# Statistics by block, residuals added at the evictions, tables stored by chunk, count rows loaded ahead and ranks per unit, in a four-layer graph network on one core

### Which function is being tuned?

```python
edge_index = jnp.stack([src, dst])
x = _layernorm(x + _L0_gnn_ref(x, edge_attr_64, ..., edge_index), axis=-1)   # attention over edges
x = _layernorm(x + _L1_gnn_ref(x, edge_index, batch0, 64, ...), axis=-1)     # global token, sums, edge attention, ffn
x = _layernorm(x + _L2_gnn_ref(x, edge_index, edge_attr_64, ...), axis=-1)   # messages through two products
x = _layernorm(x + _L3_gnn_ref(x, src, dst, ...), axis=-1)                   # three SAGE convolutions
# inside: layer norms with gains
Xn = layernorm(X, ln1_g, ln1_b); msg = (Xn @ msg_w + msg_b)[dst]
agg = segment_sum(msg, src); X = X + relu(((1.0 + eps) * Xn + agg) @ lin_w + lin_b)
# _L3: h_neigh = segment_sum(x[src], dst) / max(deg, 1); x @ w_self + h_neigh @ w_neigh + b, batch norms between
```

### What was edited?

Its parts:

- `rank_stage`: the six address conversions run once per unit on 16 columns, behind the unit's score group, and GpSimd waits per unit.
- `slots_stage` and the second `far_ends_stage` go; the load is issued in the stage of `shares0`, the three conversions run on GpSimd beside the `ev` product.
- `Chain.norm`: one `bn_stats` per block of 128 columns (25), column arithmetic on their means and variances, then out = x * rstd - mean * rstd per block: blocks 0 to 13 by VectorE, 14 to 24 by ScalarE.
- Gains and biases of ln1, ln2 and ln3 are applied as scale and bias of ScalarE's transposed evictions in the product behind them; the factor 1 + eps is multiplied into these two columns.
- Residual additions move: 2 X + bias is prepared as the bias of `out2`, X is the bias of `We`, A + X + bias that of `ffn2`; `lin`, `bn` and `sg2_pr` add each clipped chunk into the residual (`into`). `keep1` becomes a ScalarE copy beside the global token, `res3` goes.
- The tables for the gathers are stored by chunk of four blocks within the product (`store`).
- `degree_stage` goes; its three steps stand at the head of the `end2` stage, on each engine ahead of the normalisation's own work.
- The count rows of the three neighbour sums share three buffers across stages (`CountRows`): the first three are loaded in `end2`, and each stage issues the next one's first three.
- `batch_norm_stage`: sums over blocks partly by TensorE (blocks 12 to 24 of the mean, all of the variance), centring in six pieces, squares on ScalarE.

```diff
@@ rank_stage, gpsimd
-                    s, r = n % Q, n // Q
-                    if s == 0:
-                        pool.wait_ge(rowed, r + 1)
+                    s = n % Q
+                    pool.wait_ge(rowed, n + 1)
@@ rank_stage, vector
-                        if p == 1 and (not isinstance(i, int) or i):
-                            j = i - 1
-                            dve.wait_ge(ranked, Q * i)
...
+                        for n, s, _ in group(i, p, lag=2, loops=UL):
+                            dve.wait_ge(ranked, n + 1)
+                            own = slice(16 * s, 16 * s + 16)
...
@@ Chain.norm
-        self(dve.tensor_reduce(col[:, 0, :], x[:], AX, ALU.add))
-        self(dve.tensor_scalar(col[:, 0, :], col[:, 0, :], 1.0 / D, None, ALU.mult))
-        self(dve.tensor_tensor(out[:], x[:], wide(col[:, 0, :], D, full), ALU.subtract))
-        self(dve.tensor_tensor(sq[:], out[:], out[:], ALU.mult))
-        self(dve.tensor_reduce(col[:, 1, :], sq[:], AX, ALU.add))
-        self.root(dve.tensor_scalar(col[:, 1, :], col[:, 1, :], 1.0 / D, eps, ALU.mult, ALU.add), col[:, 1, :])
-        self(dve.tensor_tensor(out[:], out[:], wide(col[:, 1, :], D, full), ALU.mult))
+        stats, mean, rstd, apart = k.stats, k.col[:, 0, :], k.col[:, 1, :], k.col[:, 2, :]
+        for b in range(NB):
+            ins = dve.bn_stats(stats[:, b, :], x[:, b, :])
+        self(ins)
+        dve.tensor_tensor(mean, stats[:, :, 1], stats[:, :, 4], ALU.add)
+        dve.tensor_tensor(rstd, stats[:, :, 2], stats[:, :, 5], ALU.add)
+        self(dve.tensor_tensor(apart, stats[:, :, 1], stats[:, :, 4], ALU.subtract))
+        self(dve.scalar_tensor_tensor(apart, apart, 0.25, apart, ALU.mult, ALU.mult))
+        self(dve.scalar_tensor_tensor(rstd, rstd, 1.0 / D, apart, ALU.mult, ALU.add))
+        self.root(dve.tensor_scalar(rstd, rstd, eps, None, ALU.add), rstd)
+        self.normed += 1
+        dve.scalar_tensor_tensor(mean, mean, -0.5, rstd, ALU.mult, ALU.mult).then_inc(self.scaled, 1)
+        dve.wait_ge(self.scaled, self.normed)
+        for b in range(NORM_CUT):
+            ins = dve.tensor_scalar(out[:, b, :], x[:, b, :], k.col[:, 1, b:b + 1], k.col[:, 0, b:b + 1], ALU.mult, ALU.add)
+        self(ins)
+        dve.wait_ge(self.shared, self.normed)
@@ node_stage
+            @block.scalar
+            def _(act):
+                if per_degree is not None:
+                    act.wait_ge(spread, 1)
+                    for h in range(0, NB * P, 1600):
+                        act.copy(per_degree[:, h:h + 1600], rows[:, h:h + 1600])
+                for n, (out, x) in enumerate(norms):
+                    act.wait_ge(variances, n + 1)
+                    act.activation(k.col[:, 1, :], k.col[:, 1, :], ACT.Sqrt).then_inc(roots, 1)
+                    act.wait_ge(scaled, n + 1)
+                    for b in range(NORM_CUT, NB):
+                        ins = act.activation(out[:, b, :], x[:, b, :], ACT.Identity, bias=k.col[:, 0, b:b + 1], scale=k.col[:, 1, b:b + 1])
+                    ins.then_inc(shared, 1)
@@ product_stage
+                    if gain is None:
+                        ins = nc.scalar.copy(xt[0:K, j % 2, :, 0:m * P], pt[0:K, j % 2, :, 0:m * P])
+                    else:
+                        ins = act.activation(xt[0:K, j % 2, :, 0:m * P], pt[0:K, j % 2, :, 0:m * P], ACT.Identity, bias=gain[1], scale=gain[0])
...
+                def add_into(j):
+                    b, m = chunks[j]
+                    if relu:
+                        dve.wait_ge(clipped, j + 1)
+                    else:
+                        dve.wait_ge(written, j + 1)
+                    dve.tensor_tensor(into[:, b:b + m, 0:width], into[:, b:b + m, 0:width], out[:, b:b + m, 0:width], ALU.add)
...
+                    for j, (b, m) in enumerate(chunks):
+                        sp.wait_ge(written, j + 1)
+                        sp.dma_start(table[b * P:(b + m) * P, :].rearrange("(b p) f -> p b f", p=P), out[:, b:b + m, lo:hi]
+                                     ).then_inc(stored, 16)
+                    sp.wait_ge(stored, 16 * len(chunks))
@@ sage_sum_stage, sync (new)
+                last = NB * counts.stages
+                for b in range(3, NB + 3):
+                    if NB * turn + b < last:
+                        if b < NB + 2:
+                            sp.wait_ge(used, b - 2)
+                        else:
+                            sp.wait_ge(ended, len(cuts))
+                        counts.load(sp, NB * turn + b)
@@ batch_norm_stage
+                pe.wait_ge(step, 1)
+                for b in range(SUM_CUT, NB):
+                    pe.matmul(pr[:, 0, 0:D], k.ones[:], x[:, b, :], start=(b == SUM_CUT), stop=False)
+                pe.wait_ge(summed, 1)
+                pe.matmul(pr[:, 0, 0:D], k.ones[:], part[:], start=False, stop=True).then_inc(spread, 1)
+                for n, (b, m) in enumerate(parts):
+                    pe.wait_ge(squared, n + 1 if n < len(parts) - 1 else n + 2)
+                    for q in range(b, b + m + (n == len(parts) - 1)):
+                        mm = pe.matmul(pr[:, 1, 0:D], k.ones[:], sq[:, q, :], start=(q == 0), stop=(q == NB - 1))
...
+                for b, m in parts + [(NB - 1, 1)]:
+                    dve.tensor_tensor(x[:, b:b + m, :], x[:, b:b + m, :], over_blocks(row[:, 0], [P, m, D]), ALU.subtract).then_inc(centred, 1)
@@ build, some of the calls
-        node_stage(k, "ln1", lambda link, dve: link.norm(k, B, X, wide2[:, :, 0:D], col, k.r["ln1g"], k.r["ln1b"]), norms=1)
-        product_stage(k, "msg", [(B, D, k.w["msg"][:])], wide2, D, k.r["msg"])
+        node_stage(k, "ln1", lambda link, dve: link.norm(k, B, X), norms=[(B, X)])
+        product_stage(k, "msg", [(B, D, k.w["msg"][:])], wide2, D, k.r["msg"], gain=(k.gains[:, 0:1], k.gains[:, 1:2]))
...
+        product_stage(k, "ffn1", [(B, D, k.w["ffn1"][:])], wide2, 2 * D, k.r["ffn1"], relu=True, early=both1,
+                      gain=(k.gains[:, 4:5], k.gains[:, 5:6]))
```

More of the change, by code:

```diff
@@ L45 @@
 NCH = 4
+NORM_CUT = 14
+SUM_CUT = 12
 WARM_UP = 48
@@ L257, in weights_in @@
     loads.append((k.r["qky"][:, D:2 * D], a["L1_gnn_Wy_b"].partition_broadcast(P)))
+    k.gains = k.sb("gains", [P, 8])
+    for n, s in enumerate(("ln1_g", "ln1_b", "ln2_g", "ln2_b", "ln3_g", "ln3_b")):
+        loads.append((k.gains[:, n:n + 1], a["L1_gnn_" + s].unsqueeze(1)))
     k.eps = k.sb("eps", [P, 1])
@@ L971, in _ @@
             @block.vector
             def _(dve):
-                if degrees is not None:
-                    for b in range(NB):
-                        dve.wait_ge(rows_in[b % 3], 16 * (b // 3 + 1))
-                        dve.tensor_reduce(degrees[:, b:b + 1], rows[:, b % 3, :], AX, ALU.add).then_inc(totalled, 1)
+                for b in range(NB):
+                    dve.wait_ge(rows_in[b % 3], 16 * (b // 3 + 1))
+                    dve.tensor_reduce(degrees[:, b:b + 1], rows[:, b % 3, :], AX, ALU.add).then_inc(totalled, 1)
@@ L1754, in global_token_stage, with node_stage, _ @@
-def global_token_stage(k):
+def node_stage(k, name, program, norms=(), load=None, per_degree=None):
+    step, variances, roots, scaled, shared, inverted, spread = (k.sem(f"{name}_{s}") for s in (
+        "step", "variances", "roots", "scaled", "shared", "inverted", "spread"))
+    with ExitStack() as c:
+        rows = None if per_degree is None else k.ps(name + "_rows", [P, 8 * 512], c)
+        with k.block() as block:
+            @block.scalar
+            def _(act):
+                if per_degree is not None:
[9 more added lines that the diff above has]
+                    ins.then_inc(shared, 1)
+            if per_degree is not None:
+                @block.tensor
+                def _(pe):
+                    pe.wait_ge(inverted, 1)
+                    for b in range(NB):
+                        mm = pe.matmul(rows[:, b * P:(b + 1) * P], k.deg[:, b:b + 1].to_broadcast([P, P]), k.ident[:], start=True, stop=True)
+                    mm.then_inc(spread, 1)
+            @block.vector
+            def _(dve):
+                if per_degree is not None:
+                    dve.reciprocal(k.deg[:], k.deg[:]).then_inc(inverted, 1)
+                program(Chain(dve, step, variances, roots, scaled, shared), dve)
+            if load is not None:
+                @block.sync
+                def _(sp):
+                    load(sp)
@@ L1770, in _ @@
                 pe.matmul(pr[:, 0:D], g[:].to_broadcast([P, P]), k.w["Wg"][:], start=True, stop=True).then_inc(spread, 1)
+            @block.scalar
+            def _(act):
+                act.wait_ge(step, 1)
+                act.copy(kept[:], k.X[:]).then_inc(copied, 1)
             @block.vector
@@ L1977, in build, with sage @@
-        sage("sg1", X, k.w["s1"], k.w["n1"], k.r["s1"], A)
+        counts = CountRows(k, count_src, 3)
+        node_stage(k, "end2", end2, norms=[(A, B), (X, B)], per_degree=k.per_degree, load=counts.first)
```

(3 more changed lines are left out.)

270 lines of the change are left out of this document (129 added, 141 removed), and 3 rows, old and new, of the table rows.

### What did one profiled run look like?

One profiled execution on the slowest core, in us unless ns is written; L12 is line 12 of the kernel. 1 busy time (PEld: TensorE's weight loads), 2 busy tenths in 40 slices (PEclk: granted clock), 3 DMA queues, 4 the chain that ended last, 5 costly groups with the idle time before them and its releaser, 6 DMA issues. The chain is left out here.

```text
span 5844.8 us, 103198 instructions
## 1 busy us (share of the span) xinstructions
PE 3986.0 (68%) x27720; PEld 3325.4 (57%) x27721; DVE 3377.1 (58%) x8132; ACT 1570.2 (27%) x4579; POOL 3320.6 (57%) x3236
## 2 busy tenths in 40 slices
PE   4333333299986666647677777755999999949875
PEld 3222222299973554524666666644888889834333
DVE  7444444388985676476677777765444444441123
ACT  2000000189971467500111111111333333210000
POOL 1777777677767887000677777731777777700000
PEclk9999855599996555578788888867999999979888
DMA  7211111222210356334322222231333333436743
GB/s 229 55 53 54 53 52 53 57 62 52 52 39 17 104 156 176 117 131 150 84 76 76 77 76 77 76 35 31 76 77 77 76 77 77 73 58 232 259 176 137
DMA packets 598217, 536.13 MB, mean 92 GB/s; under 512 B 315789, under 2 KB 531593, under 8 KB 585305
## 3 DMA queue, kind: packets, MB, share of 16 engines
q1 hardware_dynamic: 481497, 370.33, 21.0%
q0 software_dynamic: 116608, 164.52, 11.9%
HBM read 389.08 MB, written 145.44 MB: 91 GB/s over the span
## 5 line engine op out<-in xcount | busy, mean ns | idle before, releaser
L1287 POOL DMA_INDIRECT es_rows<-table_kv,es_far x832 | 816.1, 981 | 726.7 <-ACT es_far L1281 499.6
L277 POOL DMA_INDIRECT ids_by_src<-src_meta,at x782 | 932.4, 1192 | 266.9 <-issue 244.6
L1287 POOL DMA_INDIRECT ms_rows<-table_a,ms_far x832 | 814.4, 979 | 459.2 <-ACT ms_far L1281 239.8
L277 POOL DMA_INDIRECT rows_by_dst<-rk_rows,at x782 | 755.2, 966 | 350.8 <-issue 237.5
L442 PE MATMUL rk_po<-rk_rhs,rk_oht 128*128 128x200 f32 x400 | 203.1, 615 | 616.8 <-DVE rk_m L594 616.8
L886 PE MATMUL ct_slots<-ct_hot 128*128 128x128 bf16 x1408 | 356.3, 280 | 216.6 <-ACT ct_slots L901 91.1
L859 DVE TENSOR_TENSOR ct_hot<-iota_h,seg_key 128x2048 bf16<-128x2048 bf16 x176 | 396.5, 2291 | 173.3 <-PE ct_slots L887 173.3
L442 PEld LDWEIGHTS rk_po<-rk_rhs,rk_oht 128*128 128x128 f32 x400 | 102.5, 317 | 639.7 <-DVE rk_m L594 519.6
L1044 PE MATMUL es_sums<-es_rows,es_woh 128*128 128x193 f32 x1664 | 424.7, 412 | 0.3 <-DVE acc L1038 0.3
L1605 DVE TENSOR_SCALAR ms_oht<-ms_nodes,iota_col 128x512 bf16<-128x512 f32 x208 | 156.1, 751 | 382.9 <-PE ms_nodes L1051 377.0
L610 DVE TENSOR_TENSOR rk_weighed<-rk_rows,att_m 128x512 f32<-128x512 f32 x100 | 69.8, 698 | 517.0 <-DMA rk_rows<-in_edge_attr 517.0
(11 more groups left out here) (462 smaller groups left out, 9967.7 us busy)
## 6 DMA issues: line engine op xcount, KB each, us to landing
sg_gs_rows<-count_src SPq DMA_DIRECT2D x75, 1600.0 KB, 6.3
count_src<-ct_out SPq DMA_DIRECT2D x625, 64.0 KB
gs_rows<-count_dst SPq DMA_DIRECT2D x25, 1600.0 KB, 6.3
count_dst<-ct_out SPq DMA_DIRECT2D x312, 128.0 KB
rows_by_dst<-blank_row SPq DMA_DIRECT2D x1, 28288.0 KB
at_rows<-rows_by_dst SPq DMA_DIRECT2D x208, 136.0 KB
ms_feat<-rows_by_dst SPq DMA_DIRECT2D x208, 128.0 KB
rk_rows<-in_edge_attr SPq DMA_DIRECT2D x390, 64.0 KB
```

Of the source, the lines that this page charges most:

```text
L277: pool.indirect_dma_start(table, bass.IndirectOffsetOnAxis(ap=at[0:lanes, place:place + 1], axis=0), rows[0:lanes], None).then_inc(sent, 16)
L1287: pool.indirect_dma_start(rows[:, s, g, 0:table.shape[1]], None, table, bass.IndirectOffsetOnAxis(ap=far[:, s, g:g + 1], axis=0)).then_inc ...
```

### How fast was the old version?

| from to (us) | what | PE | DVE | ACT | POOL | clock |
|---|---|---|---|---|---|---|
| 0 to 115 | loading, one-hots, counts, first ranks | 58 | 95 | 32 | 1 | 1.00 |
| 115 to 1119 | rest of the ranking, row scatters | 354 | 444 | 54 | 755 | 0.78 |
| 1119 to 1742 | attention sums, id scatters | 563 | 520 | 535 | 456 | 0.95 |
| 1742 to 2432 | segments, count tables | 439 | 438 | 360 | 477 | 0.57 to 0.73 |
| 2432 to 2793 | node stages of layers 0 and 1, one dense sum | 221 | 216 | 33 | 0 | 0.77 |
| 2793 to 3895 | edge sums of layer 1 | 792 | 848 | 170 | 816 | 0.81 |
| 3895 to 4063 | node stages of layers 1 and 2 | 68 | 102 | 26 | 0 | 0.65 |
| 4063 to 5158 | messages of layer 2 | 1015 | 528 | 330 | 814 | 0.99 |
| 5158 to 5845 | end of layer 2, layer 3 with three dense sums | 476 | 186 | 29 | 0 | 0.85 |

### Faster or slower?

Change in run time: -3.3%.

The kernel takes 5651.7 us after the change (median of 4 runs, 5644.0 to 5661.4) against 5839.6 before (5834.3 to 5862.7): ratio 0.967, 95% interval 0.964 to 0.970. The profiled execution of after took 5661.4 us with a span of 5659.6; the working had ended at 5660.4 for it. The total is close to the forecast, but its parts are not all: ranks, normalisations and removed passes saved less than forecast, the batch norms twice as much, and one saving of 6 us was not in the sum at all. So the first reading is an account by stage.

The account below looks back on a forecast made before the run. No single engine bounds the kernel: GpSimd's scatters, attention and gather stages own long stretches, and one engine at a time works in node stages. Terms sum to 186 us: 5846.6 to 5660.4, less 5.3 for the median, 5655; range 5625 to 5700.

Parts of the forecast that it names:

- Ranks per unit: Ranking stage: first scatter near 105.5, with a 1.15 us conversion ahead of the score; gain 9.5 us, bounds 0 to 9.5.
- Statistics: Each normalisation: 25 statistics of 128 columns on VectorE take 5.1 us, bounds 3.5 and 9.0.
- Pieces that don't overlap: Rival in the norms: statistics 0.29 or more apart, scalings 0.36; 33 us less gain, 5688 us; chance 0.14.
- Scalings: Each normalisation: VectorE's 14 scalings take 3.6 us, ScalarE's 11 take 3.3, hidden beside them; 3.65 for both.
- ScalarE's part is late: Rival in the norms: VectorE waits 2 us for ScalarE each time, 18 us in all, 5673 us; chance 0.10.
- Passes that go: Node stages and products: removed passes over [128, 3200], 3.52 us each, gain 51.5 us together, bounds 45 to 54.
- the first eviction comes some 1.5 to 2.1 us late and so does the rest: ffn1 product behind the two moved adds: evictions 1.5 to 2.1 us late, leaving a gain of 5.3 us.
- Batch norms: Two batch norms: mean gains about 0.5 us and variance 3.5; 8 us for both, bounds 0 and 16.
- 14 x 0.4: Batch norm mean: TensorE's 13 blocks and one more take 5.6 us, plus 0.6; gain about 0.5.
- 25 blocks on TensorE, which takes 8.4 at the mixed clock: Batch norm variance: TensorE's blocks take 8.4 us, starting 1.9 in, so 10.3 instead of 13.8; gain 3.5.
- 16 (clock high throughout): Batch norms' upper bound; its rival, high clock in batch norms and degrees plus faster statistics, gives 5637 us, chance 0.08.
- message clock (0.03): Rival in the message stage: TensorE's clock falls from 0.99 to 0.81, costing 146 to 226 us; chance 0.03.

Follow-up runs that it names:

- trimmed kernel: Kernel after with 15 of 25 scalings on VectorE, degree-row copies behind the first normalisation's scalings, second ffn1 add moved ahead of ffn2 evictions: 5646.7 us, ratio 0.9650.
- the execution that gave 0.50: Kernel after with each neighbour sum's first three count rows loaded in its own stage; second batch norm's mean at clock 0.50: 5686.4 us, ratio 0.9715.
- second trace of after: Kernel after, unchanged, measured and traced once more: 5662.6 us, ratio 0.9677.

### Why the prediction came out as it did

The total fell where it was forecast partly by luck, since misses of both signs met: ranks, normalisations, removed passes and the long stages gave 16 us less than forecast, batch norms and the attention stage 15 us more. By its own steps:

- **Ranks per unit.** The first scatter moved by 10.5 us, not 9.5, released as forecast; the 1.15 us for a conversion ahead of the score did not come, and GpSimd followed 0.97 us later, not 0.8. The step "they lie beside the scatters" is only shown in part: 6 to 7 us of it reach the end of the stage.
- **Statistics.** 5.1 forecast, 4.93 measured; the row of a 128-column reduce with its successor was the right neighbour. Pieces that don't overlap (0.14) would have needed 0.29 apart; it was 0.193, and 0.33 only with waits. The estimate by the 58 + FD cycles of the Trainium skill (VectorE: DVE Perf Modes, "The TRN2 errata — SBUF-src ops pay a fixed extra latency per instruction"), 4.8, was closer still. The Trainium skill's section "The DRAIN you can't avoid" on the same page, which the prediction read as a full wait behind every op, adds that a next op that is not held starts earlier; the 0.193 agrees with that. For eight copies the section found that a semaphore behind each costs nothing extra; here a wait behind each piece cost 0.13 us per statistic and 37 us in the kernel, and the measurement decides.
- **Scalings.** The mis-sized term of the norm, with the rival "ScalarE's part is late" half true: 0.66 us late, not 2. ScalarE's 0.29 came from a row with one pointer operand (a scale or bias that the instruction reads from a column, one number per partition); the new instruction has two and takes 0.386. The Trainium skill (ScalarE: Activation LUTs, "What ACT_TABLE_LOAD costs") gives 93 ns more for each pointer operand, and the two rows, 0.294 and 0.386, are 0.09 apart. They also differ in function and output type, so the runs alone don't show that the operand is the cause. Together with 0.1 of column work a norm is 11.3 us, not 10.8, 4.7 us in all.
- **Passes that go.** 48.9 for 51.5. All but one held within 0.8 us. That one is "the first eviction comes some 1.5 to 2.1 us late and so does the rest": the first came 2.2 late, the last 4.2, because the clip of chunk 0 stands in ScalarE's queue ahead of the transposes of chunk 2. The trimmed kernel got it back.
- **Stores, degrees, loads ahead.** 12.4, 8.0 and 19.1 for 12.0, 8.3 and 19. The stall of ScalarE's queue, taken as 4, was 4.4.
- **Batch norms.** The failed steps are "14 x 0.4" for the mean and "25 blocks on TensorE, which takes 8.4 at the mixed clock" for the variance. Both were priced from the degree stage of before, whose 50 passes took 8.38 us behind 54.37 us of stillness. After the change the mean follows 2 to 3 us behind a product, and its 14 blocks took 3.4 us (5262.66 to 5266.05), not 5.6. The price itself fits the low clock: in the execution that gave 0.50 they took 6.2. The two means gained 5.9 us and the two variances 10.8, 16.7 together (15.1 in the second trace of after), the "16 (clock high throughout)" that had been put at the end of the range, though the first variance ran at 0.83. The other parts of that rival, degrees and statistics, did not come.
- **The attention stage.** An omission: the diff takes six broadcast rows out of the list of loads, and no step asked which queue issues them and what stands behind it. A DMA taken away is a term, as one that is moved.
- **Long stages.** The edge stage was 1104.5 and the message stage 1099.7 us long here. In the other twelve traces of this case they are 1097.9 to 1104.5 and 1087 to 1097 us long, old and new loops mixed (they are the same), and this trace's message stage is the longest of all thirteen (1095 us in the second trace of after), so the -6.4 is put down to the spread of executions. The message clock (0.03) stayed at 0.99.

### What carries over to other kernels?

Follow every queue in which the diff changes the length, SyncE's too: six loads of 64 KB in front of a ring of row loads cost 6 us, and the whole piece makes VectorE wait 30. When you take such a stall away, find at once the engine that ends the stage next; here the stall was worth 2 us until GpSimd's scatters were moved as well, and 17 then. Price an operation on TensorE by what TensorE will do just ahead of it after the change, and as a range (the same 26 passes took 3.17 or 4.80 us), and an instruction on ScalarE by a row with the same number of pointer operands.

### What did the runs show of the hardware?

- A wait behind each of a row of independent 128-column VectorE instructions moves them from 0.19 to 0.33 us apart (statistics) and from 0.26 to 0.38 (scalings with two pointer operands).
- 50 passes of TensorE over 128 columns in float32 take 5.85 us at granted clock 1.00 and 7.48 where the clock changes on the way; 26 take 3.17 at 1.00, 4.97 behind 21.5 us of standing still (0.50 at the start), and 5.92 at 0.50. Which of them a batch norm gets differs between executions of the same code: the mean of the first batch norm took 3.17 us in one trace of after and 4.80 (clock 0.64) in the other, both 2.23 us behind a product.
- The end of the ranking stage, 782 scatters in a row, lies within 9 us between eleven traces of the same stage (1095.5 to 1104.2).
- On ScalarE, squares of 128 columns with one pointer operand (bf16 out) start 0.29 us apart, scalings with two (float32 out) 0.386.
